# VectorE makes the block-diagonal factor, GpSimd adds four rounds of exps in two pairs

## The edit

The factor `wphi` moves from GpSimd (a subtraction of the row's maximum and a product with the mask) to VectorE, where one `scalar_tensor_tensor` per half does both; it stands between `rec_0` and the third `norm` in VectorE's turn. `mask` moves to a free strip of PSUM, `a_s` gets two buffers. GpSimd adds rounds 0 and 1 where it added them before, and now also rounds 2 and 3, at the end of its turn, behind `scale_x0`. TensorE sums pair (0,1) in the same turn, and pair (2,3) and round 4 in the next turn, ahead of `rec_1`: three rounds of eight matmuls where there were four. The second copy of the reciprocals to PSUM on ScalarE moves behind the fourth exp, and some rounds of TensorE's turn change places.

```diff
@@ GpSimd @@
-            def make_w(t, u):
-                ...
-                pool.tensor_tensor(a_m[:]..., a_s[:]..., a_max[:].unsqueeze(2).to_broadcast([P, KH, F]), ALU.subtract)
-                ...
-                pool.tensor_tensor(wphi[:, u, :]..., a_m[:].unsqueeze(2).to_broadcast([P, KH * F, KL]),
-                                   mask[:].unsqueeze(1).to_broadcast([P, KH * F, KL]), ALU.mult)
...
-            def add_pair(t, u):
-                pool.wait_ge(s["exp_made"], t * 5 + 2)
-                if counts(t):
-                    pool.wait_ge(s["sums_made"], t)
-                pool.tensor_tensor(pair[:], ex[:, u, :, 0, :], ex[:, u, :, 1, :], ALU.add).then_inc(s["pair_made"], 1)
+            def add_pair(t, u, r):
+                pool.wait_ge(s["exp_made"], t * 5 + r + 2)
+                if counts(2 * t + r // 2):
+                    pool.wait_ge(s["pair_summed"], 2 * t + r // 2)
+                pool.tensor_tensor(pair[:], ex[:, u, :, r, :], ex[:, u, :, r + 1, :], ALU.add
+                                   ).then_inc(s["pair_made"], 1)
...
-                if live(t + 1):
-                    make_w(t + 1, 1 - u)
                 if live(t + 2):
-                    make_as(t + 2)
+                    make_as(t + 2, u)
                 if live(t):
                     make_vsel(t, u)
-                    add_pair(t, u)
+                    add_pair(t, u, 0)
                 if fetched is not None:
                     fetch_some(t, u, *fetched)
                 if live(t + 3):
                     scale_x0(t + 3, 1 - u)
+                if live(t):
+                    add_pair(t, u, 2)
@@ VectorE @@
+            def make_w(t, u):
+                dve.wait_ge(s["amax_made"], t + 1)
+                if counts(5 * (t - 1)):
+                    dve.wait_ge(s["phi_made"], t * 5 - 5)
+                for h in range(KH):
+                    n = F * KL
+                    dve.scalar_tensor_tensor(
+                        out=wphi[:, u, h * n:(h + 1) * n].rearrange("p (f k) -> p f k", k=KL),
+                        in0=a_s[:, u, h * F:(h + 1) * F].unsqueeze(2).to_broadcast([P, F, KL]),
+                        scalar=a_max[:, h:h + 1], in1=mask.unsqueeze(1).to_broadcast([P, F, KL]),
+                        op0=ALU.subtract, op1=ALU.mult).then_inc(s["w_made"], 1)
...
-                if live(t + 2):
-                    max_a(t + 2)
+                if live(t + 1):
+                    max_a(t + 1, 1 - u)
+                    make_w(t + 1, 1 - u)
                 if live(t - 1):
                     norm(t - 1, 1 - u, 2)
@@ ScalarE @@
-                    if r == 2 and live(t - 1) and not last_quad(t - 1):
-                        copy_rec(t - 1, 0)
-                        copy_rec(t - 1, 1)
+                    if r in (2, 3) and live(t - 1) and not last_quad(t - 1):
+                        copy_rec(t - 1, r - 2)
@@ TensorE, turn @@
                 if live(t - 1):
+                    sums_of(t - 1, 1 - u, 2)
                     sums_of(t - 1, 1 - u, Q - 1)
                 if live(t):
                     phi_of(t, u, 0, step)
...
                     phi_of(t, u, 2)
+                if live(t + 2):
+                    out0_of(t + 2, 1, step)
+                if live(t):
+                    phi_of(t, u, 3)
+                    sums_of(t, u, 0)
...
-                if live(t):
-                    phi_of(t, u, 3)
-                    sums_of(t, u, 2)
...
                     phi_of(t, u, 4)
-                    sums_of(t, u, 3)
-                    sums_of(t, u, 1)
```

More of the change, by code:

```diff
@@ L103, in cin_tower @@
         quad = cst[:, P + K:P + K + NB]
-        mask = sb("mask", [P, KL])
         mask8 = sb("mask8", [P, F8])
@@ L122, in cin_tower @@
         abc = sb("abc", [P, 2, 3, F])
-        a_s = sb("a_s", [P, KH * F])
+        a_s = sb("a_s", [P, 2, KH * F])
         a_max = sb("a_max", [P, KH])
-        a_m = sb("a_m", [P, KH * F])
         ends = sb("ends", [P, 2])
@@ L173, in cin_tower @@
         low0 = pR[:, 0, 2 * G + F:2 * G + 2 * F]
+        mask = pR[:, 1, 2 * G:2 * G + KL]
         names = """loaded_idx cw0_turned cw1_turned loaded loaded_top fetched zeroed const_step
-            ekf_kept e2_kept rows_stored e_turned e_kept er_loaded ea_loaded abc_made as_made amax_made am_made w_made
+            ekf_kept e2_kept rows_stored e_turned e_kept er_loaded ea_loaded abc_made as_made amax_made w_made
             vsel_made phi0_made guard_step phi0_shifted exp0_made sum0_made rec0_made x0_scaled x0_made
             x0_turned x0T_kept out0_made out0_kept z0_made z0_kept c_made c_stored u_loaded xphi_made
-            phi_made exp_made pair_made sums_made rec_made rec_spread rec_stored rec_copied mult_made x_summed xsum_kept spilled
+            phi_made exp_made pair_made pair_summed sums_made rec_made rec_spread rec_stored rec_copied mult_made x_summed xsum_kept spilled
             step_loaded step_turned step_kept step_made z1_added
@@ L396, in make_abc, with make_as @@
                                    w_row[:, 2:4, :], ALU.mult).then_inc(s["abc_made"], 1)
-            def make_w(t, u):
-                pool.wait_ge(s["amax_made"], t + 1)
-                if counts(t):
[L401 to L412, removed]
+            def make_as(t, u):
                 pool.wait_ge(s["ea_loaded"], t * 16 + 16)
-                if counts(t):
-                    pool.wait_ge(s["am_made"], t)
-                pool.tensor_tensor(a_s[:], ea[:], ws[:].rearrange("p h f -> p (h f)"), ALU.mult).then_inc(s["as_made"], 1)
+                if counts(t - 1):
+                    pool.wait_ge(s["w_made"], t * KH - KH)
+                pool.tensor_tensor(a_s[:, u, :], ea[:], ws[:].rearrange("p h f -> p (h f)"), ALU.mult).then_inc(s["as_made"], 1)
             def make_vsel(t, u):
@@ L489, in _ @@
             dve.memset(sel[:], 0.0).then_inc(k, 1)
-            dve.tensor_tensor(mask[:], delta[:, 0:KL], delta[:, KL:K], ALU.add).then_inc(k, 1)
+            dve.tensor_tensor(mask, delta[:, 0:KL], delta[:, KL:K], ALU.add).then_inc(k, 1)
             dve.tensor_reduce(mask8[:], ident.rearrange("p (f k) -> p f k", k=KL), AX_X, ALU.add).then_inc(k, 1)
@@ L497, in _ @@
             for h in range(KH):
-                dve.tensor_copy(sel[:, h, h:K:KH], mask[:]).then_inc(k, 1)
+                dve.tensor_copy(sel[:, h, h:K:KH], mask).then_inc(k, 1)
             dve.tensor_scalar(sgn[:], sgn[:], 2.0, -1.0, ALU.mult, ALU.add).then_inc(k, 1)
@@ L550, in make_c, with max_a @@
                 dve.tensor_tensor(c1[:], pO[:, 0:G], wq1_row[:], ALU.mult).then_inc(s["c_made"], 1)
-            def max_a(t):
+            def max_a(t, u):
                 dve.wait_ge(s["as_made"], t + 1)
                 if counts(t):
-                    dve.wait_ge(s["am_made"], t)
-                dve.tensor_reduce(a_max[:], a_s[:].rearrange("p (h f) -> p h f", h=KH), AX_X, ALU.max
+                    dve.wait_ge(s["w_made"], t * KH)
+                dve.tensor_reduce(a_max[:], a_s[:, u, :].rearrange("p (h f) -> p h f", h=KH), AX_X, ALU.max
                                   ).then_inc(s["amax_made"], 1)
+            def make_w(t, u):
[9 more added lines that the diff above has]
+                        op0=ALU.subtract, op1=ALU.mult).then_inc(s["w_made"], 1)
             def ends0(t, u):
@@ L674, in copy_rec @@
                 act.wait_ge(s["mult_made"], t * 4 + j + 1)
+                if j == 1:
+                    act.wait_ge(s["w_made"], KH * min(t + 3, QUADS) if isinstance(t, int) else t * KH + 3 * KH)
                 act.wait_ge(rec_loaded[j], t * 16 + 16)
@@ L806, in sums_of @@
             def sums_of(t, u, r):
-                if r == 1:
-                    pe.wait_ge(s["pair_made"], t + 1)
-                else:
-                    pe.wait_ge(s["exp_made"], t * 5 + r + 1)
+                if r == Q - 1:
+                    pe.wait_ge(s["exp_made"], t * 5 + Q)
+                else:
+                    pe.wait_ge(s["pair_made"], 2 * t + r // 2 + 1)
+                if r == 0 and counts(t):
+                    pe.wait_ge(s["rec_made"], t)
                 if r == 2 and counts(t):
-                    pe.wait_ge(s["rec_made"], t)
-                if r == Q - 1 and counts(t):
                     pe.wait_ge(s["xsum_kept"], t)
@@ L817, in sums_of @@
                     for b in range(NB):
-                        src = pair[:, b, h * G:(h + 1) * G] if r == 1 else ex[:, u, b, r, h * G:(h + 1) * G]
+                        src = ex[:, u, b, r, h * G:(h + 1) * G] if r == Q - 1 else pair[:, b, h * G:(h + 1) * G]
                         ins = pe.matmul(pS[K * b:K * b + K, :], sel[:, h, :], src,
-                                        start=(r == 2 and h == 0), stop=(r == Q - 1 and h == KH - 1),
+                                        start=(r == 0 and h == 0), stop=(r == Q - 1 and h == KH - 1),
                                         skip_group_check=True)
-                if r == Q - 1:
-                    ins.then_inc(s["sums_made"], 1)
```

(10 more changed lines are left out.)

## The program it belongs to

```python
for wq, wk, wv, cw in params:                       # two layers
    x0_wk = inputs * wk                             # [B, 40, 32]
    x0_wv = inputs * wv
    xi_wq = res * wq                                # layer 2: [B, 200, 32]
    phi = jnp.einsum('bfk,bgk->bkfg', x0_wk, xi_wq)
    alpha = jax.nn.softmax(phi, axis=2)             # over the 40 fields f
    x = alpha * jnp.transpose(x0_wv, (0, 2, 1))[:, :, :, None]
    out = jnp.einsum('bkc,cj->bjk', x.reshape(Bb, Kk, -1), cw[0])
    outs.append(out); res = out
z = jnp.concatenate(outs, axis=1).sum(axis=-1)
```

## The kernel as it stood

| | before |
|---|---|
| device time, median of 3 (range) | 2912.62 us (2907.79 to 2914.09) |
| profiled execution, its own time / span of its trace | 2911.25 us / 2909.4 us |
| busy: TensorE / VectorE / ScalarE / GpSimd | 90% / 68% / 58% / 81% |
| granted TensorE clock, mean | 0.981 of full speed |
| first and last start of `rec_1` (128 of them) | 130.7 and 2796.7 us |
| one turn without gathers, `rec_1` to `rec_1` (1501.40 to 1521.49) | 20.09 us |
| one turn with gathers (537.90 to 559.02) | 21.12 us |
| `wphi` product on GpSimd (128x1280), 128 of them | 2366 ns each |
| its subtraction ahead of it (128x80) | 0.32 us |
| add of a pair of rounds on GpSimd (128x1600), 128 of them | 3597 ns each |
| subtraction of 128x1600 on VectorE (L583) | 1821 ns each |
| chain of waits that ended last | PE 43%, POOL 19%, issue 11%, DVE 9%, DMA 8%, ACT 6% |

### One profiled run, no edit

One profiled execution on the slowest core, in us unless ns is written; L12 is line 12 of the kernel. 1 busy time (PEld: TensorE's weight loads), 2 busy tenths in 40 slices (PEclk: granted clock), 3 DMA queues, 4 the chain that ended last, 5 costly groups with the idle time before them and its releaser, 6 DMA issues.

```text
span 2909.4 us, 103325 instructions
## 1 busy us (share of the span) xinstructions
PE 2620.9 (90%) x42256; PEld 2067.8 (71%) x42256; DVE 1973.9 (68%) x1919; ACT 1700.7 (58%) x2243; POOL 2349.9 (81%) x1444
## 2 busy tenths in 40 slices
PE   0668989889999999999999999999999999999977
PEld 0546767667777777777777777777777777777745
DVE  1356767667777777767777677677778777777630
ACT  1346666656666666666666666665666666666521
POOL 6859999978888899988888899887888888888600
PEclk9989999999999999999999999999999999999979
DMA  3321111121222222222222222222222222222222
GB/s 89 88 61 53 51 54 52 53 64 52 56 63 69 62 75 61 71 78 68 71 71 66 68 68 64 65 67 78 75 65 70 76 63 71 71 65 73 70 81 91
DMA packets 207020, 197.02 MB, mean 68 GB/s; under 512 B 52281, under 2 KB 205497, under 8 KB 206938
## 3 DMA queue, kind: packets, MB, share of 16 engines
q1 hardware_dynamic: 201818, 193.26, 23.8%
q0 software_dynamic: 5120, 2.63, 0.6%
HBM read 141.48 MB, written 62.03 MB: 70 GB/s over the span
## 4 chain that ended last, share of the span: by engine, by line
PE 43%; POOL 19%; issue 11%; DVE 9%; DMA 8%; ACT 6%; SPq 4%; ACTq 0%; DVEq 0%; POOLq 0%
PE pO L863 10%; PE pF L838 9%; PE pSX L886 6%; PE pSX L819 6%; DVE ex L542 5%; PE pF L790 5%; POOL x L439 4%; POOL pair L431 4%; DMA er<-e_rows 3%; POOL x L436 3%; POOL x L446 3%; ACT ex L664 2%; POOL stage L380 2%; DVE sum L513 2%; PE pR L874 2%
## 5 line engine op out<-in xcount | busy, mean ns | idle before, releaser
L664 ACT ACTIVATE ex<-pF 128x1600 f32<-128x1600 f32 x640 | 967.3, 1511 | 659.0 <-PE pF L838 658.4
L542 DVE TENSOR_TENSOR ex<-ex,pR 128x2000 f32<-128x2000 f32 x512 | 1121.5, 2232 | 131.5 <-PE pR L874 86.5
L838 PE MATMUL pF<-xphi,wphi 32*128 32x200 f32 x10240 | 619.4, 356 | 78.2 <-ACT ex L664 56.0
L863 PE MATMUL pO<-cw_sb,x0T 124*128 124x200 f32 (+1 forms) x3328 | 634.9, 342 | 1.5 <-ACT x0T L651 1.5
L863 PEld LDWEIGHTS pO<-cw_sb,x0T 124*128 124x128 f32 (+1 forms) x3328 | 556.6, 191 | 62.5 <-issue 60.3
L838 PEld LDWEIGHTS pF<-xphi,wphi 32*128 32x128 f32 x10240 | 422.8, 185 | 236.2 <-ACT ex L664 104.1
L527 DVE RECIPROCAL rec<-pSX 128x200 f32<-128x200 f32 x128 | 180.2, 1408 | 564.6 <-PE pSX L819 564.6
L431 POOL TENSOR_TENSOR pair<-ex 128x1600 f32<-128x1600 f32 x128 | 460.4, 3597 | 23.7 <-ACT ex L664 23.7
L439 POOL TENSOR_TENSOR x<-x,abc 128x1600 f32<-128x1600 f32 x128 | 462.6, 3614 | 10.0
L886 PE MATMUL pSX<-ex,vsel 128*32 128x200 f32 x8192 | 443.6, 335 | 0.6 <-DVE ex L542 0.6
L446 POOL TENSOR_TENSOR x<-abc 128x1600 f32<-128x1600 f32 x128 | 368.4, 2878 | 51.4 <-PE pF L790 45.2
(11 more groups left out here) (87 smaller groups left out, 2532.7 us busy)
## 6 DMA issues: line engine op xcount, KB each, us to landing
rec_bc<-r_rows SPq DMA_DIRECT2D x254, 200.0 KB
c_rows<-c SPq DMA_DIRECT2D x256, 100.0 KB
u<-c_rows SPq DMA_DIRECT2D x128, 200.0 KB, 2.4
cwq<-cw_b SPq DMA_DIRECT2D x96, 195.3 KB
x_scratch<-xsum SPq DMA_DIRECT2D x128, 125.0 KB, 2.7
xq<-x_scratch SPq DMA_DIRECT2D x96, 125.0 KB
r_rows<-rec SPq DMA_DIRECT2D x127, 50.0 KB, 1.9
ex<-cw_b SPq DMA_DIRECT2D x32, 195.3 KB
```

The costliest lines, as they stand in the source:

```text
L542: dve.tensor_tensor(ex[:, u, b, :, :], ex[:, u, b, :, :], pR[:, b % 2, 0:KH * G].unsqueeze(1).to_broadcast([P, Q, KH * G]), ALU.mult).then ...
L664: nc.scalar.activation(ex[:, u, :, r, :], pF[:, :, 0:KH * G], ACT.Exp).then_inc(s["exp_made"], 1)
L838: ins = pe.matmul(pF[:, b, h * G:(h + 1) * G], wphi[K * b:K * b + K, u, n:n + P], xphi[K * b:K * b + K, u, h * G:(h + 1) * G], start=True, ...
L863: ins = pe.matmul(pO[:, 0:G], x0T[0:n, ch, :], cw0_sb[0:n, ch, :], start=(ch == 0), stop=(ch == NCH - 1))
```

## Timing with the edit

Run time went up by 5.5%.

The changed kernel takes 3073.7 us, median of 4 runs (3067.34 to 3074.38), against 2912.74 us before (2907.79 to 2914.09). The ratio is 1.0549, 95% interval 1.0535 to 1.0563: 161 us slower.

The account below looks back on a forecast made before the run. The prediction took a new one-turn ring through GpSimd's second add to bound the kernel: 2912 + 88 (turns without gathers) + 105 (with gathers), about 3100, given as 3095 us for a little hidden in stalls, range 3045 to 3130.

Parts of the forecast that it names:

- the loop would set the turns without gathers, at 21.35 us: From rec_1 through rec_0, scalings, GpSimd's second add and TensorE's sums to the next rec_1: 21.35 us against 20.09 before.
- The term from `rec_1` to the end of `rec_0`: VectorE's stretch from rec_1's start through the norms to rec_0's end, taken as 9.3 us from the earlier profile.
- 1.3 us more in each of 68 turns: Growth forecast for turns without gathers, 88 us in all.
- turns with gathers would take 23.35 us: GpSimd's first add waits for the second exp; gathers, scalings, second add and sums follow: 23.35 us against about 21.6.
- The growth per turn: Turns with gathers: plus 1.75 us in each of 60, 105 us in all.
- The total: Whole kernel: 2912 + 88 + 105, about 3100 us, given as 3095 us.
- the 10 us taken off for turns that stall anyway: At the start of each chunk: a little of the loss may be hidden there, so 3095 us instead of about 3100.
- VectorE's two products would fit into its 3.59 us of idle time: VectorE, idle ahead of rec_1: two products of 640 elements, about 0.75 us each, 1.5 us together, would fit.
- the strongest way to the other side: Second add finds unseen slack, TensorE alone bounds turns without gathers, saving 0.7 us in each of 68: about 2865 us; faster 0.04.

## Review

### Why the prediction was right

The main cause of the 161 us is GpSimd's second add, which closes a loop of one turn. In turns without gathers the loop is `rec_1`, the norms and `rec_0` on VectorE, the two scalings of layer 1 and then the second add on GpSimd, two rounds of sums on TensorE, and the next `rec_1`. Before, TensorE's own 20.0 us set such a turn; after, the rows of this loop add up to all of its 21.01 us. In turns with gathers it runs from the sums through the first two exps, GpSimd's first add and the gathers to the same scalings, second add and sums: 22.83 us, where a turn took 21.1. With the second add at half its size (it leaves out the second half of each row) and all else as changed, the time fell from 3073.7 to 2966.5 us; with 0.75 us more of GpSimd work inside the loop, right ahead of the second add, it rose to 3166.2 (one run), and with the same work ahead of the first add it stayed at 3075.6. So the sum of GpSimd's work does not explain the loss. Nor do VectorE's products: with the two adds and the factor left on GpSimd the kernel took 3132.8 us (one run). TensorE's new order and the products are both kept with the half-size add, and together with the half add they cost the 54 us that it did not give back.

Point by point:

- That the loop would set the turns without gathers, at 21.35 us: it does, at 21.07. The term from `rec_1` to the end of `rec_0` was taken as 9.3 and is 9.0, because TensorE's first phi matmuls (outer products) no longer wait for ScalarE's copies of the transposes (0.17 us in that turn before) and start 0.31 us ahead of `rec_1` (2416.99 against 2417.30) where they started with it before (1501.41 and 1501.40), and the normalising begins that much sooner. The forecast was 1.3 us more in each of 68 turns; of the 67 that there are, 60 got 1.0 each.
- That turns with gathers would take 23.35 us, with the first add held by the second exp and the gathers behind it: the mechanism is as said, at 22.89. The exp ends 4.88 us after `rec_1` instead of 5.3, for the same reason. The growth per turn was forecast at 1.75 and is 1.77, but that is luck: both kernels' turns were set about half a us too long (23.35 for 22.89 after, and 21.6 for 21.1 before), and the two errors cancel.
- The total was forecast at 3095, 21 us too high, within the range of 3045 to 3130. Its own terms, 2912 + 88 + 105, add up to 3105; the 10 us taken off for turns that stall anyway had no row behind them. Of the 88 us forecast for turns without gathers 60 were found, of the 105 for turns with gathers 96, and 4 more where the stretches change.
- That VectorE's two products would fit into its 3.59 us of idle time: they cost nothing that shows in the changed kernel (with the two adds but the factor still on GpSimd, a turn without gathers took 21.15 us, with the factor on VectorE 21.07), and with the pairs as before and only the factor moved the kernel took 2898.2 us, 0.4% less than before. They take 1.67 us together, not 1.5. But the reason given was wrong: idle time ahead of `rec_1` is not room. In the kernel with the half-size second add VectorE still sat idle 2.3 us ahead of `rec_1`, while its products stood in a second loop of 20.3 us: `rec_1`, all of VectorE's work to the last norm, TensorE's last contraction, transposes and two rounds of sums, and the next `rec_1`.
- For the same reason the strongest way to the other side, 2865 us if TensorE alone bounded the turn, was not to be had: with the second add halved, the turns without gathers stayed at 20.38 us, above the 20.00 before, and the kernel at 2966.5 us, still 2% slower than before. The prediction did not see this loop. How much of the 161 us each loop would take alone can't be split further; in turns without gathers the second is hidden under the first by about 0.7 us, as TensorE's wait of 0.63 us for the add shows.

The Trainium skill, in "Perfetto Trace Analysis", section "Identifying the Most-Contended Engine", takes the engine with the highest occupancy as the one to relieve first (for TensorE it goes by other measures than matmul time). The trace does not bear this out as a guide to where time is lost here: GpSimd was 81% busy before and after, and the same 0.75 us more of its work a turn cost 2 us in all in one place and 92 in another. The section "Optimization Strategy" of the same page of the Trainium skill asks of each gap which instruction it waits for. The trace agrees that this leads to the loop: TensorE's new gap ahead of its sums, 115 us in all, ends with GpSimd's add.

The Trainium skill, in "GPSIMD Engine Reference", section 3.1 on elementwise work, puts an element of a two-input operation at about 2.6 cycles, at 1.2 GHz an estimate of 2.17 ns. The trace agrees: from 800 to 1600 elements the add grew from 1.90 to 3.60 us, 2.13 ns each.

### What to carry to other kernels

Where engines hand work round in a fixed order, a turn is as long as its longest loop from an instruction to its next self, across all engines. Before work is added at the end of one engine's list, write down each loop that passes through that place with its rows' times and compare it with the turn: the busy shares don't show it, and idle time of an engine on the loop is not room. Relieving the longest loop gives only the distance to the next: here 1.7 us less in the add gave 0.7 us in a turn without gathers.

### What the runs showed of the hardware

TensorE's granted clock dropped for a few microseconds in some turns with gathers of the changed kernel and of every variant with its order of sums. It has no visible part in the 161 us: the 20 turns without gathers ran at a clock of 1.00 before and after, and of 16 turns with gathers in the changed kernel the four with the drop (mean clock 0.93) took 22.8 to 23.1 us, the others 22.8 to 22.9, since TensorE's wait of 1.62 us for the second add, in each of the others, was 0.35 or none in these four. It costs time once the add is no longer what comes last. In the kernel with the second add at half its size most turns with gathers take 21.1 to 21.2 us and about every third 22.5 to 22.9; of 16 of them the six long ones had a mean clock of 0.93, the others 1.00. Two stretches of one of the long ones (us, busy time of each engine, PEclk the granted clock, DMA share, GB/s):

```profile
978.00:984.00 6.00, 4.80 (x140) 3.62 (x132) 5.93 (x7) 3.53 (x7) 5.92 (x2) 1.00 0.02 3
984.00:990.00 6.00, 5.40 (x59) 4.45 (x63) 1.19 (x2) 3.90 (x7) 4.26 (x5) 0.72 0.32 89
```

Over 984.6 to 987.4 the clock was 0.55, near the lower level of 1.2 GHz, and TensorE's 13 transposes, which stand ahead of the sums in the loop, took 2.79 us where they took 1.63 in the turn before. TensorE had been idle for about 1.1 us ahead of the last contraction and 0.6 us ahead of the transposes; but it had been so in the turn before too, at a clock of 1.00. In the kernel before, too, TensorE had waits of up to 1.25 us in such turns and kept 1.00. So what decides it stays open. It explains why this kernel's turns with gathers average 21.80 and not 21.2, and it is the likely reason why 0.75 us more of GpSimd work ahead of the full second add cost 0.99 us in turns with gathers and 0.70 in the others: ten of the 16 turns took 23.5 to 23.6 us, 0.7 more than the changed kernel's, and the other six 23.8 to 25.0 (mean clock of the 16 turns 0.94, in the changed kernel 0.98).

Two copies of the 128x640 product on VectorE took 1.67 us together but are given as 878 ns each on the page: instructions of one engine overlap a little, and start to start is the measure for a sum.
